# Both attentions: waits of TensorE that another of its waits implies are dropped, and two tiles' normalised rows share one wait

**Profiler page.** How to read it: one execution, slowest core, us unless ns; L and a number is a source line. 1 busy time by engine, 2 the same in 40 slices (tenths; PEclk the granted TensorE clock), 3 DMA queues, 4 the chain that set the end, 5 groups by cost and what they waited for, 6 DMA issues and landing times. The chain is left out here.

```text
span 2986.1 us, 44588 instructions
## 1 busy us (share of the span) xinstructions
PE 2775.6 (93%) x15405; PEld 2353.0 (79%) x15405; DVE 1879.9 (63%) x3808; ACT 1384.5 (46%) x3375; POOL 710.1 (24%) x660
## 2 busy tenths in 40 slices
PE   6899999999999957999599999999999999998999
PEld 5788788888788845887477888888888888886887
DVE  6777777677777656432466666666666666665432
ACT  4566666566666545321334444444444444443321
POOL 2446555555555520000302101010101010000000
PEclk8999999999999986999799999999999999999999
DMA  4122212222221132000203102020202020003000
GB/s 168 67 90 89 77 59 78 85 72 85 75 75 61 40 117 117 1 1 5 63 1 71 36 12 46 3 55 1 57 1 57 1 57 1 1 1 117 15 18 25
DMA packets 73005, 149.44 MB, mean 50 GB/s; under 512 B 6304, under 2 KB 39632, under 8 KB 72528
## 3 DMA queue, kind: packets, MB, share of 16 engines
q1 hardware_dynamic: 72784, 146.59, 15.6%
HBM read 125.33 MB, written 21.23 MB: 49 GB/s over the span
## 5 line engine op out<-in xcount | busy, mean ns | idle before, releaser
L1653 ACT ACTIVATE ab_prob<-psum,ab_ng 128x512 f32<-128x512 f32 x256 | 176.3, 689 | 220.3 <-DVE ab_ng L1747 216.9
L1659 ACT ACTIVATE ab_pt_hi<-psum 128x512 fp32r<-128x512 f32 x256 | 139.6, 596 | 187.9 <-PE psum L1539 187.5
L84 PE MATMUL psum<-ab_xt_hi,ab_w_hi 128*128 128x512 f32 x512 | 205.3, 401 | 10.5 <-DVE ab_xt_lo L149 4.5
L1474 POOL TENSOR_TENSOR ab_w_lo<-ab_w_raw,ab_w_hi 128x1024 fp32r<-128x1024 f32 x16 | 40.2, 2514 | 735.0 <-ACT ab_w_hi L1629 735.0
L84 PE MATMUL psum<-ab_xt_hi,ab_w_lo 128*128 128x512 f32 x512 | 204.5, 399 | 0.0
L84 PE MATMUL psum<-ab_xt_lo,ab_w_hi 128*128 128x512 f32 x512 | 203.1, 397 | 0.0
L709 POOL TENSOR_SCALAR aa_prob<-aa_prob,aa_ri 128x128 f32<-128x128 f32 (+3 forms) x256 | 138.6, 554 | 260.9 <-DVE aa_ri L1221 260.9
L1470 POOL TENSOR_TENSOR ab_w_raw<-ab_w_raw,ab_w_sc 128x1024 f32<-128x1024 f32 x32 | 76.8, 2401 | 518.5 <-DMA ab_w_sc<-in_wq_scales 346.6
L1761 DVE TENSOR_TENSOR ab_pt_lo<-psum,ab_pt_hi 128x512 fp32r<-128x512 f32 x256 | 164.5, 683 | 48.6 <-ACT ab_pt_hi L1659 48.4
L84 PE MATMUL psum<-aa_wq_hi,aa_xs 128*128 128x512 f32 x512 | 194.5, 425 | 0.0
L1744 DVE TENSOR_REDUCE ab_mx<-psum 128x1 f32<-128x512 f32 x256 | 175.8, 687 | 1.4 <-PE psum L84 1.1
(11 more groups left out here) (250 smaller groups left out, 8721.7 us busy)
## 6 DMA issues: line engine op xcount, KB each, us to landing
aa_xs<-xt_dram SPq DMA_DIRECT2D x112, 512.0 KB, 3.9
w_dram<-wt_a SPq DMA_DIRECT2D x1, 8448.0 KB, 23.4
xt_dram<-aa_xs SPq DMA_DIRECT2D x16, 512.0 KB, 2.9
wt_b<-w_dram SPq DMA_DIRECT2D x9, 768.0 KB, 10.2
qz_raw<-in_w SPq DMA_DIRECT2D x2, 2816.0 KB, 18.6
aa_stage<-in_Wo SPq DMA_DIRECT2D x16, 256.0 KB, 2.6
ab_w_raw<-in_wq_codes SPq DMA_DIRECT2D x8, 512.0 KB, 4.0
ab_w_sc<-in_wq_scales SPq DMA_DIRECT2D x32, 128.0 KB, 6.1
```

Of the source, the lines that this page charges most:

```text
L84: ins = pe.matmul(out, lhs, rhs, start=fresh and n == 0, stop=n == len(terms) - 1, skip_group_check=True)
L1474: po.tensor_tensor(w2[1][:, n, :], w_raw[:, n, :], f32(w2[0][:, n, :]), ALU.subtract).then_inc(s_wlo_vo.sem)
L1653: ac.activation(prob[:, t % 2, :], b_sc[t % 2][:, :], ACT.Exp, bias=ng[:, t:t + 1], scale=SCALE, accum_out=rs[:, t:t + 1]).then_inc(s_exp.sem)
L1659: ac.activation(pt[0][:, :, t * P:(t + 1) * P], b_t[t % 2][:, :].rearrange("p (j t) -> p j t", j=TPB), ACT.Copy).then_inc(s_thi.sem)
```

**Old kernel.**

| what | value |
|---|---|
| time, median of 3 runs | 2993.76 us (2992.19 to 2995.3) |
| the profiled execution: time, span | 2988.31 us, 2986.1 us |
| granted TensorE clock, mean | 0.968 of full speed |
| TensorE busy with products | 2775.6 us, 93% of the span |
| VectorE, ScalarE, GpSimd busy | 1879.9 us (63%), 1384.5 us (46%), 710.1 us (24%) |
| 0 to 1070 us (attention A): TensorE busy | 990.03 us |
| 1420 to 2620 us (attention B): TensorE busy | 1144.95 us |

**Computes.**

```python
x = x + attn_a(layernorm(x))    # 4 x 512 tokens, 512 features; 16 query heads, 4 key/value heads, 128 wide
x = x + ffn(layernorm(x))       # ternary weights
x = x + attn_b(layernorm(x))    # 16 heads, 128 wide
x = x + ffn(layernorm(x))

def attn_a(x):
    q, k, v = x @ Wq, x @ Wk, x @ Wv
    o_gla = gated_linear_attention(softmax(q), softmax(k), v, log_sigmoid(k) / 16)
    y = softmax(causal(rotary(q) @ rotary(k).T / sqrt(128))) @ v
    return (0.5 * y + 0.5 * o_gla) @ Wo

def attn_b(x):
    q, k, v = x @ (wq_codes * wq_scales) + bq, ...      # k and v in the same way
    return softmax(q @ k.T / sqrt(128)) @ v @ (wo_codes * wo_scales) + bo
```

**Change tried.** In both attentions waits are dropped from TensorE's stream whose event is implied by an earlier or another wait of TensorE; some are kept only for the first or last step or tile in which nothing implies them. In attention B the two tiles of a pair no longer each wait for their own normalised rows: the first of the pair waits for the rows of the second tile (`s_norm.at(s, t + 1)`), and the second waits for nothing. The wait for the bank that the turn overwrites stays for the third tile alone, and the scores' wait for the exponentials goes. No product, tile, buffer or order of work is changed.

```diff
--- before.py
+++ after.py
@@ -750,8 +750,10 @@
                     slot = u_turn["q", m] % RING
                     if ks[0] == 0:
                         pe.wait_ge(s_xs[slot].sem, s_xs[slot].at("q", m))
-                        pe.wait_ge(s_qraw.sem, s_qraw.at(m - 1))
-                        pe.wait_ge(s_add.sem, s_add.at(m - 4))
+                        if m < 4:
+                            pe.wait_ge(s_qraw.sem, s_qraw.at(m - 1))
+                        else:
+                            pe.wait_ge(s_add.sem, s_add.at(m - 4))
                     for k in ks:
                         if m % (B * TPB) == 0:
                             pe.wait_ge(s_wlo.sem, s_wlo.at(i, "q", k))
@@ -816,9 +818,11 @@
                 def scores(n, pair):
                     W, c = wide(n), n % TPB
                     if pair[0] == 0:
-                        pe.wait_ge(s_qtlo.sem, s_qtlo.at(n))
-                        pe.wait_ge(s_klo.sem, s_klo.at(n // TPB))
-                        pe.wait_ge(s_exp.sem, s_exp.at(n - 1, GRP - 1))
+
+                        if (n - 1) % TPB == 0 or n == 0:
+                            pe.wait_ge(s_qtlo.sem, s_qtlo.at(n))
+                        if n % TPB == 0:
+                            pe.wait_ge(s_klo.sem, s_klo.at(n // TPB))
                     else:
                         pe.wait_ge(s_exp.sem, s_exp.at(n, 1))
                     for h in pair:
@@ -830,8 +834,8 @@
                 def linear(n):
                     cols = slice(n % TPB * P, (n % TPB + 1) * P)
                     pe.wait_ge(s_qgtlo.sem, s_qgtlo.at(n))
-                    pe.wait_ge(s_kgtlo.sem, s_kgtlo.at(n // TPB))
-                    pe.wait_ge(s_diag.sem, s_diag.at(n - 1))
+                    if n % TPB == 0:
+                        pe.wait_ge(s_kgtlo.sem, s_kgtlo.at(n // TPB))
                     matmuls(pe, b_d[:, :], products([x[:, cols] for x in kgt], [x[:, :] for x in qgt])).then_inc(s_lin.sem)
 
                 def turn_probs(s, h):
@@ -848,15 +852,15 @@
                     pe.transpose(b_d[:, h * P:(h + 1) * P], prob[:, h, c * P:(c + 1) * P], g.ident[:, :]).then_inc(s_tpd.sem)
 
                 def carried(s):
-                    pe.wait_ge(s_slo.sem, s_slo.at(s))
                     pe.wait_ge(s_olo.sem, s_olo.at(s - 1))
                     matmuls(pe, b_o[:, :], products([x[:, :] for x in state2], [x[:, :] for x in qgt])).then_inc(s_int.sem)
 
                 def outer(s):
                     _, k, c = of(s)
                     pe.wait_ge(*kv_free("u", s))
-                    pe.wait_ge(s_kglo.sem, s_kglo.at(k))
-                    pe.wait_ge(s_vlo.sem, s_vlo.at(k, 1))
+                    if c == 0:
+                        pe.wait_ge(s_kglo.sem, s_kglo.at(k))
+                        pe.wait_ge(s_vlo.sem, s_vlo.at(k, 1))
                     matmuls(pe, b_kv[:, 0:D], products([x[:, c * D:(c + 1) * D] for x in kg2],
                                                        [x[:, k % 2, c, :] for x in v])).then_inc(s_u.sem)
 
@@ -867,7 +871,8 @@
                         return [t for j in js for t in products([x[:, k % 2, j, :] for x in v],
                                                                 [x[:, j * GW:(j + 1) * GW] for x in pt])]
                     if c > 0:
-                        pe.wait_ge(s_plo.sem, s_plo.at(s, GRP - 1))
+                        if s == S - 1:
+                            pe.wait_ge(s_plo.sem, s_plo.at(s, GRP - 1))
                         matmuls(pe, b_o[:, :], block_terms(range(c)), fresh=False)
                     else:
                         pe.wait_ge(s_olo.sem, s_olo.at(s - 1))
@@ -877,9 +882,11 @@
                 def project_out(s, hs):
                     i = s // (B * TPB)
                     if hs[0] == 0:
-                        pe.wait_ge(s_olo.sem, s_olo.at(s))
+                        if (s + 1) % TPB == 0 or s == S - 1:
+                            pe.wait_ge(s_olo.sem, s_olo.at(s))
                         pe.wait_ge(s_qraw.sem, s_qraw.at(min(s + 3, S - 1)))
-                        pe.wait_ge(s_add.sem, s_add.at(s - 1))
+                        if s + 3 >= S:
+                            pe.wait_ge(s_add.sem, s_add.at(s - 1))
                     for h in hs:
                         if s % (B * TPB) == 0:
                             pe.wait_ge(s_wlo.sem, s_wlo.at(i, "o", h))
@@ -1504,7 +1511,8 @@
                     n = "qk".index(which)
                     w = w_of(n, KC)
                     pe.wait_ge(s_pj.sem, max(turn[use] - 1, 0))
-                    pe.wait_ge(s_wlo_qk.sem, s_wlo_qk.at(p, n))
+                    if (b, h) == (0, 0):
+                        pe.wait_ge(s_wlo_qk.sem, s_wlo_qk.at(p, n))
                     if p == 0 and h == 0:
                         pe.wait_ge(norm.s_lo.sem, norm.s_lo.at(b * TPB + TPB - 1))
                     terms = [t for k in range(KC) for t in products(
@@ -1516,7 +1524,8 @@
                     for i in range(2):
                         use = ("v", p, b, i)
                         pe.wait_ge(s_pj.sem, turn[use] - 1)
-                        pe.wait_ge(s_wlo_vo.sem, s_wlo_vo.at(p, 2))
+                        if (b, i) == (0, 0):
+                            pe.wait_ge(s_wlo_vo.sem, s_wlo_vo.at(p, 2))
                         for t in range(2):
                             toks = slice((2 * i + t) * P, (2 * i + t + 1) * P)
                             terms = [y for k in range(KC) for y in products([x[:, b, k, toks] for x in xt],
@@ -1524,17 +1533,20 @@
                             ins = matmuls(pe, bank(use)[:, t * PW:(t + 1) * PW], terms)
                         ins.then_inc(s_pj_mm.sem)
 
+
+
                 def scores(s, tiles):
                     if tiles[0] == 0:
                         pe.wait_ge(s_pj.sem, s_pj.at("k", s))
                     for t in tiles:
-                        pe.wait_ge(s_exp.sem, s_exp.at(*divmod(s * TPB + t - 2, TPB)))
                         terms = products([x[:, s % 2, t * P:(t + 1) * P] for x in q2], [x[:, s % 2, :] for x in k2])
                         matmuls(pe, b_sc[t % 2][:, :], terms).then_inc(s_s.sem)
 
                 def turn_probs(s, t):
-                    pe.wait_ge(s_norm.sem, s_norm.at(s, t))
-                    pe.wait_ge(s_t.sem, s_t.at(*divmod(s * TPB + t - 2, TPB)))
+                    if t % 2 == 0:
+                        pe.wait_ge(s_norm.sem, s_norm.at(s, t + 1))
+                    if t == 2:
+                        pe.wait_ge(s_t.sem, s_t.at(s, 1))
                     for j in range(TPB):
                         ins = pe.transpose(b_t[t % 2][:, j * P:(j + 1) * P], prob[:, t % 2, j * P:(j + 1) * P], g.ident[:, :])
                     ins.then_inc(s_tp.sem)
@@ -1544,8 +1556,8 @@
                     toks = slice(half * TOK // 2, (half + 1) * TOK // 2)
                     pe.wait_ge(s_t.sem, s_t.at(s, 2 * half + 1))
                     if half == 0:
-                        pe.wait_ge(s_pj.sem, s_pj.at("v", p, b, 1))
-                        pe.wait_ge(s_olo.sem, s_olo.at(s - 2))
+                        if h == 0:
+                            pe.wait_ge(s_pj.sem, s_pj.at("v", p, b, 1))
                         if p == 0 and h == 1 and b + 1 < B:
                             pe.wait_ge(norm.s_lo.sem, norm.s_lo.at((b + 2) * TPB - 1))
                     terms = [y for j in range(TPB) for y in products([x[:, j, h * D:(h + 1) * D] for x in v2],
@@ -1558,9 +1570,11 @@
                     w = w_of(3, PAIR)
                     for t in range(TPB):
                         use = ("o", p, b, t)
-                        pe.wait_ge(s_olo.sem, s_olo.at(p * STEPS + b * PAIR + 1))
+                        if t == 0:
+                            pe.wait_ge(s_olo.sem, s_olo.at(p * STEPS + b * PAIR + 1))
+                            if b == 0:
+                                pe.wait_ge(s_wlo_vo.sem, s_wlo_vo.at(p, 3))
                         pe.wait_ge(s_pj.sem, turn[use] - 1)
-                        pe.wait_ge(s_wlo_vo.sem, s_wlo_vo.at(p, 3))
                         terms = [y for h in range(PAIR) for y in products([x[:, h, t * P:(t + 1) * P] for x in o2],
                                                                           [x[:, h, :] for x in w])]
                         matmuls(pe, bank(use)[:, :], terms).then_inc(s_pj_mm.sem)
```

**Forecast.** TensorE was taken to set the pace in both attentions. Satisfied waits (at most 1.3 us in attention B) and 3.6 us of issue idle time gave 0 to 5 us; 3 us off made 2991 us, range 2982 to 2998.

**Outcome.** Run time stayed within half a per cent, up by 0.22%.

The changed kernel takes 2999.93 us (median; 2994.75 to 3005.28) where the kernel before, in the same runs, takes 2993.8 us: a ratio of 1.0022 with a 95% interval of 1.0015 to 1.0029. It is slower by some 6 us.

The account below looks back on a forecast made before the run.

Parts of the forecast that it names:

- the unlikely way to a slower end: Attention B, two tiles sharing one wait for normalised rows: 3050 us at worst, about 3005 us for a fifth; slower had chance 0.06.
- The price: Attention B, first turn of a pair starting later under the wait for the second tile's rows: up to four turns, 0.44 us.
- The count: Attention B, how many of 128 pairs start late: hardly any, as turns waited for the rows only twice, 0.5 us in all.
- The satisfied waits: TensorE's stream: each is hidden behind queued products to within about 0.01 us, at most 1.3 us at attention B's 128 pairs.
- the other term: Attention B, TensorE's idle time that nothing but the issue of instructions explains, which could go: 3.6 us.

**Why the prediction was wrong.**

**The main cause: the wait that two tiles share.** The whole measured loss, a ratio of 1.0022 (1.0015 to 1.0029), hangs on the one line by which the first tile of a pair in attention B waits for the second tile's normalised rows. That line alone in the kernel before gave 2997.28 us against 2992.04 us, 1.0019 (1.0010 to 1.0028); the full change without it gave 2992.74 us against 2992.04 us, 1.0002 (0.9993 to 1.0011). The prediction was 2991 us, 3 us less than before; it named this line as the unlikely way to a slower end, and the kernel took 2999.93 us, 6 us more.

**The step that failed: an absent wait was read as slack.** The prediction priced the shared wait at up to 0.44 us for a pair, four turned blocks, and set its count to almost nothing, because the kernel before waited for these rows only twice, 0.5 us in all. The price was right: at the last step of each of the first seven passes the way from the last query product to the first score grew from 1.08 to 1.51 us, 0.43 us. The count was wrong. With own waits, the second tile's rows are needed only after the first tile has been turned, 0.4 us later, and rows that arrive within those 0.4 us show no wait at all. In the last step of the first pass the second tile's rows were ready 0.38 us after TensorE had begun to turn the first, just in time. The shared wait asks for them 0.4 us earlier, and the hidden lateness comes to light. What should have been read is the distance from the end of VectorE's multiplication of the second tile (its row's start plus duration) to the start of the first turn, for every pair. In the one trace of the kernel before, these rows are ready after the first turn has begun in 12 of the 128 pairs: by 0.38 us at the last steps of the first seven passes, by 0.62 to 0.84 us at three steps beside a product of GpSimd, and by 0.74 and 0.75 us in the two pairs of the very last step. In all other pairs they are ready some 0.45 us or more ahead. At no more than the 0.44 us of four turns each, that is 7 x 0.38 + 5 x 0.44 = 4.9 us, an estimate that could have been made beforehand. Where the first seven are, is also seen in the program: just before the last step of each pass but the last, VectorE splits two blocks of the next pass's weights (2.36 us for the two in the profile before) ahead of the maxima of those tiles.

**The size.** In the profile of the kernel with the shared wait alone, the last steps of seven passes give 7 x 0.43 = 3.0 us. In the very last step TensorE has no projections of a next step to do ahead of the turns; its two pairs wait 0.63 and 1.44 us there, and the way from the product ahead of each pair to the product behind it took 1.0 us longer than before, for both together. The rest comes from steps in which GpSimd multiplies weights while VectorE multiplies the second tile: that took 2.67 us instead of 0.49 us. The kernel before turns the first tile's four blocks during such a delay and then waits 0.29 us; with the shared wait TensorE stands for 0.86 us and turns them afterwards, 0.4 us. Four such steps in the same profile make 4 x 0.4 = 1.6 us, and 3.0 + 1.0 + 1.6 = 5.6 us stands beside 2997.28 - 2992.04 = 5.2 us measured for it; the sum is an estimate from one execution, the slowest of its eleven, and how many steps a product of GpSimd holds up changes with the execution (two in the profile of the changed kernel). With own waits put back at the last steps only, the kernel took 1.0013 (1.0004 to 1.0021) of the time before, and with them put back everywhere else 1.0021 (1.0012 to 1.0030): both places cost, in shares that these runs don't resolve. That VectorE's weight split is what makes the rows late at the last steps is read from the order of its rows and wasn't tried apart.

**The gain that didn't come: the dropped waits are worth nothing that shows.** The prediction gave them 0 to 5 us and took 3 us off. 787 wait instructions went, and with the shared line undone the time was 1.0002 (0.9993 to 1.0011) of the time before, which leaves out a gain of 3 us (0.9990). The satisfied waits were rightly put at next to nothing; mis-sized was the other term, 3.6 us of idle time in attention B for which only the issue of instructions was left as a cause. It shrank by some 0.7 us. The trace shows it in place: eight turned blocks took 1.04 us with two waits in their middle and 1.04 us with none, and a query product started 0.03 us after the turned tile ahead of it with three waits between them and with two. These rows read as if a satisfied wait were passed while earlier products still run. The only place where a gain could be seen is those idle moments, each ahead of an output projection, 0.17 us where it was 0.21 us, some 17 times: 0.7 us.

**What misled in the two profiles.** They differ by 8.2 us where the medians differ by 6, and 3.4 us of that lie in attention A, in three waits of TensorE for VectorE's `aa_decay`, of 1.43 us where they were 0.29 us. At these places VectorE and GpSimd start instructions that both read SBUF within 0.06 us of each other, and one of them is stretched, VectorE's from 0.69 to 1.84 us or GpSimd's from 1.29 to 1.78 us. The Trainium skill, in "SBUF — State Buffer" (section "SBUF: two separate sides"), calls the port pair that the two engines share an exclusive lock which the first to start holds for its whole instruction, against a VectorE instruction with two SBUF inputs when GpSimd's reads SBUF too. The traces agree that one of the two goes at its usual pace while the other takes longer, 1.84 us or 1.78 us; that the first to start wins can't be read from them, because VectorE's instruction is on record as level or up to 0.06 us ahead both where it is stretched and where it isn't. These waits aren't due to the change: with attention A as it was before, two of the three waits were long as well, and the full change with own waits was as fast as the kernel before with two of them long in its profile, and with all three long once a further wait of GpSimd, which held nothing back, was added (1.0002, 0.9993 to 1.0010). A kernel that fixes the order of the two wasn't measured, so what these waits cost on average is open.

**What to carry to other kernels.**

A wait that is never seen in the trace may be met with only 0.06 us to spare, as here in the first pass: before a wait is moved earlier or merged with a later one, subtract the time at which the data is ready from the time at which it would now be needed, at every step, and count the steps where that is negative. The few in which the producer has extra work, or the one that waits has less, can make the whole cost, here 12 of 128. Satisfied waits in the stream of an engine that is busy with queued work are not worth removing for their own sake; dropping 787 such instructions moved the time by nothing that could be measured. A difference between two single profiles that stands in a part the loss can't come from should be looked for in another execution of the old code before it is explained by the new.

**What the runs showed of the hardware.**

Which of VectorE and GpSimd is stretched at an almost simultaneous start isn't stable from execution to execution: of the three places in attention A VectorE lost none in the profile of the kernel before, two with the same attention A in the kernel with only the shared wait, and all three after the change, each at some 1.15 us; in the eight profiles together it lost at 14 of 24. One such loss cost more than its wait. In the changed kernel TensorE's granted clock fell after the first of them from 1.00 to 0.50 of full speed, that is from 2.4 to 1.2 GHz; the stretches from 301.7 us, busy time and then granted clock, after the change and before it:

```profile
301.70:302.70 1.00, 1.00 (x4) 0.50 0.00 0
302.70:304.50 1.80, 1.80 (x7) 0.50 0.01 2
...
302.70:304.50 1.80, 1.80 (x11) 1.00 0.00 0
```

Before it fell the engine had waited 1.44 us and then 0.9 us with two turned blocks between; in the kernel before, with 0.30 us in place of the 1.44 us, the clock stayed at 1.00 in the same stretch. At the lower clock two query products that start 0.23 us apart in the kernel before started 0.43 us apart.
